# Two-step graph attention kernel: exponentials between the output copies, remainders inside the adjacency product, and GpSimd sums during VectorE's searches

### Which function is being tuned?

```python
S = S + eye(n)
Rf = S / clip(S.sum(axis=1, keepdims=True), 1e-12)
Rb = S / clip(S.sum(axis=0), 1e-12)[:, None]
Xf, Xb, Xa = (X, X, X)
Z = zeros_like(X)
for s in range(2):
    A = _adj_from_feats(Xa, W1, W2, W3)   # softmax of (Xa@W1)@W2@(Xa@W3).T, cut to the top 0.9, softmax again
    Xf = Rf @ Xf
    Xb = Rb @ Xb
    Xa = A @ Xa
    Z = Z + (Xf @ U1[s] + Xb @ U2[s] + Xa @ U3[s])
Y = X + Z
return x + (Y - mean(Y)) / sqrt(var(Y) + 1e-05) * gamma + beta     # X = relu(layernorm(x))
```

### Which lines change?

- Step 0, ScalarE: the exponentials of the next pair are placed between the two output copies and the remainder copies, one after each output copy; they stood after all of them.
- Step 0, TensorE: the remainder product of the second tile (`remainders(1)`) moves into the adjacency product, after the second slab part of the first tile. The stores of the queries on the sync queue are split accordingly.
- Step 1, VectorE: both row maxima come before the second `collect`; `finish` no longer adds the parts; the first guess comes right after `finish`, ahead of `window`; the early probe stands between the two keeping passes.
- Step 1, GpSimd: it adds the parts (`sum_parts`, the second one scaled by ScalarE beforehand) once the second listing has begun, and does gamma, beta and residual of the pair before (`scale_and_add`) once the first listing has begun. The store of the output and the load of `xres` follow that.

```diff
 # sync queue
-                    if step and end and (not isinstance(g, int) or g >= 2):
-                        store_out(g - 2)
...
-                                    store_queries(g - 1)
+                                    store_queries(g - 1, 0)
...
-                                wait(sp, y_done, TILES * (g - 1) + a - TILES + 1)
-                                sp.dma_start(xres[a], x3[bass.ds(t, 1)].rearrange("t p d -> p (t d)")).then_inc(part_loaded[a], 16)
+                    if step and end:
+                        if not isinstance(g, int) or g >= 2:
+                            store_out(g - 2)
+                        for a in range(TILES):
+                            sp.dma_start(xres[a], x3[bass.ds(TILES * (g - 1) + a, 1)].rearrange("t p d -> p (t d)")).then_inc(xres_loaded[a], 16)
                     if begin:
-                        for a in range(TILES):
-                            for p in range(PARTS):
-                                if a or p >= 2:
-                                    load_slab(a, p)
+                        for p in range(2, PARTS):
+                            load_slab(0, p)
+                    if step == 0 and end:
+                        store_queries(g - 1, 1)
+                    if begin:
+                        for p in range(PARTS):
+                            load_slab(1, p)
...
 # TensorE
                             project(1)
-                            remainders(1)
+                            if not begin:
+                                remainders(1)
...
                                 last.then_inc(slab_used, 1)
+                                if step == 0 and end and a == 0 and p == 1:
+                                    remainders(1)
...
 # ScalarE
                         if step:
                             for a in range(TILES):
+                                act.wait_ge(part_loaded[a], 16 * g)
+                                act.activation(part[a][:, D:2 * D], part[a][:, D:2 * D], ACT.Copy,
+                                               scale=ratio[:, bass.ds(TILES * (g - 1) + a, 1)]).then_inc(part_scaled, 1)
+                            for a in range(TILES):
...
                             round_kq(0)
                             copy_out(0)
+                            if begin:
+                                wait(act, probed, PROBE_PASSES * rounds(0, g + 1))
+                                exponential(0, g + 1, 1 - par, 0)
                             round_kq(1)
                             copy_remainders(0)
                             copy_out(1)
+                            if begin:
+                                exponential(0, g + 1, 1 - par, 1)
                             copy_remainders(1)
...
-                    elif begin:
+                    elif begin and (step or not end):
...
 # GpSimd
-                    if end and step == 1:
-                        for a in range(TILES):
-                            n = 2 * (TILES * (g - 1) + a) + 1
-                            pool.wait_ge(y_ready, TILES * (g - 1) + a + 1)
-                            pool.wait_ge(part_loaded[a], 32 * g)
-                            pool.tensor_tensor(y[a], y[a], gb[:, 0, :], ALU.mult).then_inc(pool_chain, 1)
-                            pool.wait_ge(pool_chain, n + 1)
-                            pool.tensor_tensor(y[a], y[a], gb[:, 1, :], ALU.add).then_inc(pool_chain, 1)
-                            pool.wait_ge(pool_chain, n + 2)
+                    def scale_and_add(pair):
+                        for a in range(TILES):
+                            pool.wait_ge(y_ready, TILES * pair + a + 1)
+                            pool.wait_ge(xres_loaded[a], 16 * (pair + 1))
+                            pool.tensor_tensor(y[a], y[a], gb[:, 0, :], ALU.mult).then_inc(pool_scaled, 1)
+                            pool.wait_ge(pool_scaled, 2 * (TILES * pair + a) + 1)
+                            pool.tensor_tensor(y[a], y[a], gb[:, 1, :], ALU.add).then_inc(pool_scaled, 1)
+                            pool.wait_ge(pool_scaled, 2 * (TILES * pair + a) + 2)
                             pool.tensor_tensor(y[a], y[a], xres[a], ALU.add).then_inc(y_done, 1)
 
-                slots(slot, pool, step)
+                    def sum_parts(pair):
+                        for a in range(TILES):
+                            pool.wait_ge(op_copied, per_tile(1, pair, a) + 1)
+                            pool.wait_ge(part_scaled, TILES * pair + a + 1)
+                            pool.tensor_tensor(y[a], y[a], part[a][:, 0:D], ALU.add).then_inc(pool_summed, 1)
+                            pool.wait_ge(pool_summed, TILES * pair + a + 1)
+                            pool.tensor_tensor(y[a], y[a], part[a][:, D:2 * D], ALU.add).then_inc(y_sum, 1)
+
+                    if step == 1 and end:
+                        if g >= 2:
+                            if solve:
+                                pool.wait_ge(listing[0], g + 1)
+                            scale_and_add(g - 2)
+                        if solve:
+                            pool.wait_ge(listing[1], g + 1)
+                        sum_parts(g - 1)
+                        if not solve:
+                            scale_and_add(g - 1)
+
+                slots_in_line(slot, step)
...
 # VectorE
-                    def collect(a):
+                    def collect(a, first=False):
...
-                        dve.drain()
+                        if first and step:
+                            dve.drain().then_inc(listing[a], 1)
+                        else:
+                            dve.drain()
...
-                        if first and begin:
+                        if first and begin and step == 0:
                             dve.wait_ge(e_ready, per_tile(step, g + 1, TILES))
                             together(first_guess())
...
                             dve.scalar_tensor_tensor(es[a][:, 0:N], es[a][:, 0:N], T["t"][:, a:a + 1], es[a][:, 0:N],
                                                      ALU.is_ge, ALU.mult, accum_out=T["mge"][:, a:a + 1])
+                            if begin and a < EARLY[step] - 1:
+                                dve.wait_ge(probed, PROBE_PASSES * (rounds(step, g + 1) + a + 1))
+                                together(early_probe(1 - par, a))
...
-                            if begin:
-                                for p in range(EARLY[step] - 1):
-                                    dve.wait_ge(probed, PROBE_PASSES * (rounds(step, g + 1) + p + 1))
-                                    together(early_probe(1 - par, p))
...
-                        dve.wait_ge(op_copied, per_tile(step, g - 1, TILES - 1) + 1)
-                        dve.tensor_copy(cols[:, 2, :], ratio[:, bass.ds(TILES * (g - 1), TILES)])
-                        for a in range(TILES):
-                            dve.wait_ge(part_loaded[a], 32 * g)
-                            dve.tensor_tensor(y[a], y[a], part[a][:, 0:D], ALU.add)
-                        dve.drain()
-                        for a in range(TILES):
-                            dve.scalar_tensor_tensor(y[a], part[a][:, D:2 * D], cols[:, 2, a:a + 1], y[a], ALU.mult, ALU.add)
-                        dve.drain()
+                        dve.wait_ge(y_sum, TILES * g)
...
-                        for a in range(TILES):
-                            collect(a)
-                            if begin:
-                                row_max(a)
+                        collect(0, True)
+                        if begin:
+                            row_max(0)
+                        if begin and step:
+                            row_max(1)
+                        collect(1, True)
+                        if begin and step == 0:
+                            row_max(1)
                         if end and step:
                             finish(step, g)
+                        if begin and step:
+                            dve.wait_ge(e_ready, per_tile(step, g + 1, TILES))
+                            together(first_guess())
                         window(True)
```

More of the change, by code:

```diff
@@ L137, in gnn_program @@
         yrstd = sb("yrstd", [P, TILES])
-        cols = sb("cols", [P, 3, TILES])
         spare = w[:, 6 * CHUNK:]
@@ L231, in gnn_program @@
         part_loaded = [sem(f"part_loaded{a}") for a in range(TILES)]
+        xres_loaded = [sem(f"xres_loaded{a}") for a in range(TILES)]
+        part_scaled = sem("part_scaled")
+        y_sum = sem("y_sum")
+        pool_scaled = sem("pool_scaled")
+        pool_summed = sem("pool_summed")
+        listing = [sem(f"listing{a}") for a in range(TILES)]
         aim_set = sem("aim_set")
@@ L412, in slot, with store_queries @@
                         store_out(GROUPS - 1)
-                def store_queries(pair):
-                    for a in range(TILES):
[L416 to L421, removed]
+                def store_queries(pair, a):
+                    t = TILES * pair + a
```

(9 more changed lines are left out.)

### What did one profiled run look like?

How to read it: one execution, slowest core, us unless ns; L and a number is a source line. 1 busy time by engine, 2 the same in 40 slices (tenths; PEclk the granted TensorE clock), 3 DMA queues, 4 the chain that set the end, 5 groups by cost and what they waited for, 6 DMA issues and landing times.

```text
span 2564.9 us, 31349 instructions
## 1 busy us (share of the span) xinstructions
PE 2114.3 (82%) x8746; PEld 1503.5 (59%) x8746; DVE 2039.6 (80%) x5665; ACT 1250.2 (49%) x1756; POOL 126.9 (5%) x171
## 2 busy tenths in 40 slices
PE   2768994998999989706999999586998999999555
PEld 1447773777777778605455655445566566556245
DVE  1377887888777877884888988889889889889883
ACT  3444553554555555303355554444655655655321
POOL 1010000000000000000000000000000000000001
PEclk9989997999999999958999999797999999999877
DMA  4453443444445554100321121020211211211100
GB/s 121 113 133 77 113 106 88 96 114 98 106 102 125 125 127 95 50 0 27 113 71 45 42 63 52 22 58 17 74 33 41 74 34 40 74 48 33 34 17 21
DMA packets 95033, 180.94 MB, mean 71 GB/s; under 512 B 9440, under 2 KB 54944, under 8 KB 94880
## 3 DMA queue, kind: packets, MB, share of 16 engines
q1 hardware_dynamic: 87392, 135.07, 18.0%
q0 software_dynamic: 7488, 44.31, 9.0%
HBM read 158.89 MB, written 20.45 MB: 70 GB/s over the span
## 4 chain that ended last, share of the span: by engine, by line
DVE 48%; PE 28%; DVEq 7%; issue 7%; ACT 7%; DMA 3%; SPq 0%; POOL 0%; ACTq 0%; POOLq 0%
PE ax L500 14%; DVE e L1333 7%; DVE w L1036 6%; DVE found L1184 5%; DVE w L1180 4%; DVE negmax L990 4%; PE sg L647 3%; DVE e L1343 3%; PE tr L478 3%; DVEq L952 2%; ACT e L768 2%; DVEq L1182 2%; DVE w L1340 2%; PE lg L518 2%; PE lg L519 2%
## 5 line engine op out<-in xcount | busy, mean ns | idle before, releaser
L647 PE MATMUL sg<-feat,slab 128*128 128x257 f32 (+1 forms) x2704 | 902.2, 490 | 44.5 <-DMA slab<-in_adjt 39.8
L647 PEld LDWEIGHTS sg<-feat,slab 128*128 128x128 f32 x2704 | 508.9, 190 | 421.7 <-issue 326.2
L858 ACT ACTIVATE junk<-e,minus_t 128x3327 fp8e4<-128x3327 f32 x144 | 442.2, 3071 | 236.2 <-DVE minus_t L1029 150.6
L478 PE MATMUL tr<-ident,e 128*128 128x128 f32 x1352 | 207.0, 281 | 256.3 <-DVEq L1351 145.4
L775 ACT ACTIVATE e<-lg 128x512 f32<-128x512 f32 (+1 forms) x350 | 196.3, 565 | 437.5 <-PE lg L519 437.0
L707 ACT ACTIVATE pt<-tr 128x512 f32<-128x512 f32 (+1 forms) x442 | 238.0, 556 | 282.8 <-PE tr L478 282.1
L500 PE MATMUL ax<-xa,pt 128*128 128x256 f32 x1352 | 338.1, 394 | 45.4 <-ACT pt L707 45.4
L478 PEld LDWEIGHTS tr<-ident,e 128*128 128x128 f32 x1352 | 171.8, 145 | 303.9 <-DVEq L1351 111.0
L500 PE MATMUL ax<-feat,pt 128*128 128x256 f32 x1352 | 331.1, 387 | 6.1 <-ACT pt L707 6.1
L1036 DVE SCALAR_TENSOR_TENSOR w<-e,tx 128x3327 f32<-128x3327 f32 x84 | 309.4, 3684 | 7.5 <-issue 0.6
L500 PEld LDWEIGHTS ax<-xa,pt 128*128 128x128 f32 x1352 | 253.7, 197 | 82.7 <-ACT pt L707 34.9
(11 more groups left out here) (263 smaller groups left out, 1903.0 us busy)
## 6 DMA issues: line engine op xcount, KB each, us to landing
slab<-in_adjt SPq DMA_DIRECT2D x104, 448.0 KB, 3.4
xa<-in_adjt POOLq DMA_DIRECT2D x52, 832.0 KB, 8.6
slab<-in_adjt SPq DMA_DIRECT2D x104, 384.0 KB, 3.2
part_dram<-part SPq DMA_DIRECT2D x26, 256.0 KB, 4.0
part<-part_dram SPq DMA_DIRECT2D x26, 256.0 KB, 2.9
xa<-in_x SPq DMA_DIRECT2D x1, 3328.0 KB, 15.3
qh<-q_hi SPq DMA_DIRECT2D x52, 64.0 KB, 2.7
ql<-q_lo SPq DMA_DIRECT2D x52, 64.0 KB, 2.8
```

The source lines that it names most:

```text
L478: last = pe.transpose(tr[i][:, b * P:(b + 1) * P], s, ident[:, :])
L647: last = pe.matmul(dst, slab[p % 2][:, b, :], rhs, start=j == 0, stop=False)
L858: act.activation(junk[:, 0:N], es[a][:, 0:N], fn, bias=minus_t[:, a:a + 1], accum_out=into[:, a:a + 1], saturate=False).then_inc(probed, 1)
```

### How long did it take before?

| | before |
|---|---|
| median of 3 runs | 2563.26 us (2561.37 to 2566.29) |
| profiled execution, its own time | 2566.66 us |
| span of its profile | 2564.9 us |
| mean granted TensorE clock | 0.934 |
| TensorE matmul busy | 2114.3 us (82%) |
| VectorE busy | 2039.6 us (80%) |
| ScalarE busy | 1250.2 us (49%) |
| GpSimd busy | 126.9 us (5%) |
| chain that ended last | VectorE 48%, TensorE 28%, ScalarE 7%, VectorE's sequencer 7%, issue 7%, DMA 3% |

### What was expected?

The prediction took VectorE to set the pace where the change acts: 2563 us less 16 for step 0 and 22 for step 1, plus 4 for waits, scaling and tail, gave 2529; it predicted 2530 us, range 2510 to 2554.

### Did it help?

New time over old: 0.9778, so faster.

| | before | after |
|---|---|---|
| median | 2564.14 us (2561.37 to 2566.29, 4 runs) | 2507.57 us (2506.82 to 2509.82, 4 runs) |
| ratio to before | | 0.9778 (95% interval 0.9766 to 0.979) |
| span of the profile | 2564.9 us | 2508.0 us |
| mean granted TensorE clock | 0.934 | 0.944 |
| VectorE busy | 2039.6 us | 1989.3 us |

The kernel is 56.6 us (2.2%) faster; 2530 us, with a range of 2510 to 2554, had been forecast.

A forecast was written before the change was run, and what follows sets the result against it.

The forecast's parts named there:

- the sum for step 1: Step 1, VectorE busy without a break: 1.85 us less a slot, 22 us over twelve slots, less 4 us subtracted.
- The sums moved to GpSimd: Step 1: copy, sums and scaled sums leave VectorE, 1.85 us a slot, 22 us; GpSimd's four fit behind the MAX8 passes.
- the 4 us given back: Subtracted from the gain for the first guess's wait in step 1, the ScalarE scaling and the longer GpSimd tail.
- The earlier probing round of ScalarE: Step 1: second probing round starts earlier, between the keeping passes; exponentials some 5 us sooner, first guess's wait under 0.5 us.
- Step 0: Second exponential ends about 2.7 us sooner; 2.5 us in each of seven slots of twelve, little elsewhere: about 16 us.
- The remainders inside the product: Step 0, TensorE: the remainders placed inside the adjacency product cost it nothing new.
- The strongest way to the other side: Step 1 waits 3.1 and 1.5 us a slot against 1.85 saved, step 0 TensorE-bound: 2597 us; slower given 0.07.

### Why was the prediction right and where it was wrong?

**The main cause.** The kernel became 56.6 us faster, and 34 us had been forecast. What the forecast lacked is a collision that ended. Put in alone, its end gave 27.8 us, the sums on GpSimd 23.2 us (not clearly apart from it in the noise) and the change of step 0 18.6 us. In the kernel before, GpSimd did gamma, beta and residual right behind VectorE's closing normalisation, just when VectorE ran the small instructions of the early probe. Six of those with two input tensors each waited for GpSimd's running operation of 0.73 us to end, so that instructions of 0.16 us took 0.41 to 0.66 us and the stretch up to the next scan 6.03 us in place of 3.32 us, in eleven slots. With GpSimd's work deferred by a slot, and only the output store and the load of `xres` moved with it, the kernel before took 2537.4 us, 27.8 us less, though VectorE executed the same instructions. With that work put back at once into the kernel after, it took 2527.6 us, 20 us more, and the stretch was 6.04 us again. So without the end of the collision the change would have come to 2527.6 us, close to the 2530 us forecast: what the sum did contain was nearly its size.

The Trainium skill, SBUF — State Buffer, sections "SBUF: two separate sides" and "Who interferes with whom", states this rule: a VectorE instruction with two inputs in SBUF contends with a GpSimd instruction that reads SBUF, and whichever starts first keeps the shared ports for its whole instruction. The traces agree in the stretched instructions (0.65 us, ending 0.02 us behind GpSimd's), in those with one input (0.15 to 0.17 us beside GpSimd) and in MAX8 (eight in 4.05 us with GpSimd at work).

**The step that failed** is the sum for step 1: it took off VectorE only the instructions that the change removes, 22 us, and gave back 4 us, 18 us net. The twelve periods of step 1, from one slot's search to the next, became 36.8 us shorter. The collision, worth 20 us on top of the rest, was missing from the sum: the move of gamma, beta and residual on GpSimd was put at nothing. It could be read from the trace before: GpSimd's six operations stood there at 1849.64 to 1854.27 us, and VectorE's 0.65 us instructions beside them.

**The sums moved to GpSimd** were forecast at 1.85 us a slot, 22 us. Alone they gave 23.2 us (20.5 us in the periods of step 1). Right, and GpSimd's four sums did fit behind the MAX8 passes in the kernel after. Of the 4 us given back, the scaling on ScalarE showed in TensorE's wait before the last projection products, 1.7 to 1.9 us a slot in place of 0.9 to 1.1; the longer tail at the end did not come (from the last slot's first listing to the end it is 96.6 us, and was 97.5).

**The earlier probing round of ScalarE** was expected to let TensorE start earlier and bring the exponentials 5 us sooner, so that the first guess would hardly wait (under 0.5 us). VectorE did wait 1.4 to 2.3 us for the exponentials in seven slots of step 1, 13.0 us in all. And the order was worth nothing: the kernel after with VectorE's old order took 2506.2 us against 2507.6 us. With the old order too, ScalarE's probing held TensorE's copies only in the three slots in which VectorE searches a further window (17.0 us in all), where TensorE waits 18 us or more for VectorE in any case. Once VectorE's slots are short enough to sit inside TensorE's, the hold of the kernel before (42.3 us) is gone without a new order. What the order is worth in a kernel in which VectorE still sets the pace was not measured alone.

**The parts do not add up**, which the sum did not foresee either. Alone, the deferred work, the sums and step 0 gave 27.8, 23.2 and 18.6 us, 69.6 us together, and the whole change 56.6 us. In step 1 the deferred work shortened the periods by 25.2 us and the sums by 20.5 us, 45.7 us together if they were independent; both with the old order gave 40.3 us, and with the new order 36.8 us. VectorE had dropped below TensorE's own time. In the eight slots without the step's edge or a further window, TensorE needs 90.3 to 90.6 us from the end of one adjacency product to the next, where it took 90.6 to 96.6 us before, with the same work; its idle time in them is 2.2 to 2.6 us. VectorE's slack shows as the waits for exponentials, 13.0 us in all, which were gone when the collision was put back, and the chain that ended last went from 48% on VectorE to 63% on TensorE.

**Step 0** was forecast at 16 us (its seven slots at 2.5 us would make 17.5); the twelve periods gave 18.3 us, and its change alone 18.6 us. The mechanism held: from the first output copy to the end of the second exponential it was 12.85 us and is 9.91 us in each of eleven slots, 2.9 us sooner where 2.7 had been forecast; the wait for the exponentials fell from 42.5 to 14.1 us, and the end of TensorE's adjacency product took its place with 25.7 us. The spread over the slots was not as forecast: the gain is 3.0 to 3.6 us in four slots and 5 us in the other eight together. In three of the four, TensorE had waited for VectorE before, 2.8 to 30.7 us.

**The remainders inside the product** were said to cost TensorE nothing new. That held, but it hid what they are for: with the exponentials moved and the second remainders left behind the projection, TensorE waited 1.4 us a slot for the rounding that now stood behind the first exponential, and step 0 took 904.0 us, as long as before the change (903.9). In this order of ScalarE's work the move of the exponentials is worth nothing without it. About 3 us of these 18 us are not explained by the waits.

**The strongest way to the other side**, the first guess waiting 3.1 us and the early probe 1.5 us with step 0 bound by TensorE, came about only in part: step 0 is bound by TensorE now, but only after its gain, and the first wait was 2.3 us at most in the slots behind the step's edge.

### What carries over to other kernels?

When work goes from VectorE to GpSimd, or is moved in time on GpSimd, look at what VectorE runs beside it: compare the duration of the same small two-input instruction in a stretch with GpSimd idle and one with it busy, and place GpSimd's operations beside instructions with one input. If two engines are nearly balanced, count the gain on the slower one only down to the time that the other needs by itself, and sum the parts with that bound, not one by one. And if an instruction is put ahead of another in one engine's queue, look for who waits for the one behind it: here 18 us hung on the place of a product that takes 0.5 us.

### What did the runs show of the hardware?

A VectorE instruction with two input tensors of two elements per partition takes 0.16 us alone and up to 0.73 us beside GpSimd's elementwise operations: its length is the rest of the running GpSimd operation. In the kernel before, 65 such instructions that began during a GpSimd operation ended 0.01 to 0.03 us behind it; the 23 that began in its last 0.06 us took their usual 0.14 to 0.16 us. None waited for a second operation, even where GpSimd's next one had already begun: one ended at 1851.99 us, 0.02 us behind the operation that it had met, and GpSimd's next stood at 1851.93 us.

The other way round, GpSimd's operations took 0.72 to 0.74 us beside these small instructions. They took 0.82 to 0.87 us only where they began about 0.5 us after the start of VectorE's normalisation of twice 256 elements, which has one input tensor and runs 0.74 us; this is so at the end of the program too, where VectorE runs nothing behind it.

In step 1, leaving out the step's edge and the three slots with a further window, TensorE's granted clock was 1.00 (2.4 GHz throughout) in slots in which ScalarE's copies held it for 0.5 to 2.1 us, and 0.96 to 0.98 in slots in which they held it for 3.8 to 5.7 us; the attention products of the latter took 2 us longer (41.5 to 41.7 us in place of 39.6 or 39.7).
